# Reordering the two half-tiles of block-local attention in a fused attention and feed-forward kernel

## The diff under test

The loop over halves is cut into four local functions with unchanged bodies: `attn_A` (scores, softmax, diagonals), `attn_T` (transpose and copy to `attnT`), `attn_O` (value product and copy to `aoT`) and `wout_st` (output projection and residual). They are then called in a new order, which is the program order of every engine. Before, it was A(0,0), A(0,1), T(0,0), O(0,0), T(0,1), O(0,1), wout(0), and the same for half 1. The instructions, tiles and PSUM spaces are the same.

```diff
-                for st in range(2):
-                    for hh in range(2):
+                def attn_A(st, hh):
+                    for hh in (hh,):
...
-                    for hh in range(2):
+                def attn_T(st, hh):
+                    for hh in (hh,):
...
+                def attn_O(st, hh):
+                    for hh in (hh,):
+                        eo = hh * 1024
                         bank = hh
...
+                def wout_st(st):
                     w = P.acq("ps23") + [("ve", mil["aoT", t, st, 1]), ("sc", mil["bcast"]), ("sp3", mil["rwout"])]
...
+                attn_A(0, 0)
+                attn_A(0, 1)
+                attn_T(0, 0)
+                attn_T(0, 1)
+                attn_O(0, 0)
+                attn_A(1, 0)
+                attn_O(0, 1)
+                attn_A(1, 1)
+                wout_st(0)
+                attn_T(1, 0)
+                attn_T(1, 1)
+                attn_O(1, 0)
+                attn_O(1, 1)
+                wout_st(1)
```

## The computation

```python
x = _layernorm(x + _L0_attn_ref(x, W_qkv, b_qkv, W_out, b_out))
x = _layernorm(x + _L0_ffn_ref(x, w_gate, w_up, w_down))
# attention (16 heads of 64, blocks of 64 tokens)
qkv = x @ W_qkv.T + b_qkv            # q is scaled by 64 ** -0.5
attn = softmax(einsum('bhnld,bhnmd->bhnlm', qb, kb), axis=-1)
out = einsum('bhnlm,bhnmd->bhnld', attn, vb)
out @ W_out.T + b_out
# feed-forward (hidden 3072)
h = silu(x @ wg.T) * (x @ wu.T)
h @ wd.T
```

## Baseline

| what | value |
|---|---|
| time, median of 2 runs | 2863.29 us (2840.75 and 2885.82) |
| the profiled execution's own time | 2834.62 us |
| its span (slowest core) | 2833.1 us |
| TensorE matmul busy | 2028.2 us (72%) |
| VectorE busy | 803.0 us (28%) |
| ScalarE busy | 467.6 us (17%) |
| granted TensorE clock, mean of a core | 0.805 to 0.812 of full speed |
| TensorE waiting for `attnT` at the value product | 157.1 us |
| TensorE waiting for the diagonals at the transpose | 55.3 us |
| TensorE waiting for `aoT` at the output projection | 30.3 us |

### One profiled run, no edit

How to read it: one execution, slowest core, us unless ns; L and a number is a source line. 1 busy time by engine, 2 the same in 40 slices (tenths; PEclk the granted TensorE clock), 3 DMA queues, 4 the chain that set the end, 5 groups by cost and what they waited for, 6 DMA issues and landing times.

```text
span 2833.1 us, 27251 instructions; the slowest of 8 cores (2817.9 to 2833.1 us)
## 1 busy us (share of the span) xinstructions
PE 2028.2 (72%) x10560; PEld 1014.5 (36%) x10560; DVE 803.0 (28%) x1282; ACT 467.6 (17%) x867; POOL 66.8 (2%) x111
## 2 busy tenths in 40 slices
PE   1656259557897659857797659966697578976696
PEld 1433123224443334324443325423443244433342
DVE  2443001143213341143213341043322432133421
ACT  0121101012211212111211212011210112112110
POOL 2000000100000000000000000000000000000000
PEclk9966679957897769967898669967798678977698
DMA  9999974700241004410152003510053002520043
GB/s 175 168 110 142 237 210 118 186 22 16 82 148 67 31 15 122 131 45 16 50 159 89 15 30 90 156 38 30 15 156 114 27 16 72 152 74 16 2 132 104
DMA packets 258830, 253.55 MB, mean 89 GB/s; under 512 B 88608, under 2 KB 221744, under 8 KB 258128
## 3 DMA queue, kind: packets, MB, share of 16 engines
q1 hardware_dynamic: 216576, 121.65, 17.1%
q0 software_dynamic: 19280, 86.11, 13.6%
q10 hardware_dynamic: 22848, 44.05, 4.8%
HBM read 216.13 MB, written 56.62 MB: 96 GB/s over the span
## 4 chain that ended last, share of the span: by engine, by line
PE 56%; DVE 16%; SPq 9%; DMA 9%; issue 3%; ACT 3%; another core or an unknown queue 3%; DVEq 0%; ACTq 0%; POOL 0%; POOLq 0%
PE ps L763 23%; PE ps L389 8%; PE ps L818 7%; SPq L289 7%; PE ps L574 6%; DMA wdb<-wdT_s 4%; PE ps L423 3%; DVE attnT L538 2%; DVE diag L508 2%; DMA wdb<-wd_nat 2%; DVE stats L491 2%; PE ps L472 2%; PE ps L466 2%; SPq L263 1%
## 5 line engine op out<-in xcount | busy, mean ns | idle before, releaser
L763 PE MATMUL ps<-x1T,wgu 128*128 128x512 bf16 x3072 | 671.0, 382 | 82.1 <-DMA wgu<-wuT_s 80.6
L763 PEld LDWEIGHTS ps<-x1T,wgu 128*128 128x128 bf16 x3072 | 301.9, 98 | 448.5 <-issue 91.9
L818 PE MATMUL ps<-wdb,hT 128*128 128x512 bf16 x1536 | 348.5, 384 | 59.8 <-DMA wdb<-wdT_s 26.6
L781 DVE TENSOR_TENSOR hT<-silu,ps 128x512 bf16<-128x512 bf16 x192 | 131.9, 687 | 742.5 <-PE ps L763 618.1
L389 PE MATMUL ps<-xT,RWqkv 128*128 128x256 bf16 x2048 | 261.1, 295 | 23.7 <-DVE xT L371 23.6
L818 PEld LDWEIGHTS ps<-wdb,hT 128*128 128x128 bf16 x1536 | 146.4, 98 | 261.9 <-issue 102.2
L389 PEld LDWEIGHTS ps<-xT,RWqkv 128*128 128x128 bf16 x2048 | 202.8, 105 | 81.7 <-issue 27.4
L574 PE MATMUL ps<-RWout,aoT 128*128 128x512 bf16 x512 | 189.5, 537 | 30.3 <-DVE aoT L563 30.3
L423 PE MATMUL ps<-RWqkv,xT 128*128 128x512 bf16 x512 | 146.4, 438 | 83.2 <-DVE vtok L435 56.2
L775 ACT ACTIVATE silu<-ps 128x512 bf16<-128x512 f32 x192 | 114.6, 597 | 521.3 <-PE ps L763 521.2
L397 ACT ACTIVATE qkT<-ps,bqkvT_s 128x256 bf16<-128x256 f32 x256 | 121.5, 474 | 397.8 <-PE ps L389 397.8
(11 more groups left out here) (71 smaller groups left out, 1177.0 us busy)
## 6 DMA issues: line engine op xcount, KB each, us to landing
wgu<-wgT_s SPq DMA_DIRECT2D x64, 768.0 KB, 5.0
wgu<-wuT_s SPq DMA_DIRECT2D x64, 768.0 KB, 7.0
wdb<-wdT_s ACTq DMA_DIRECT2D x84, 512.0 KB, 3.6
xf<-x POOLq DMA_DIRECT2D x16, 1024.0 KB, 5.4
y<-x POOLq DMA_DIRECT2D x16, 1024.0 KB, 5.6
x<-wqkv POOLq DMA_DIRECT2D x24, 512.0 KB, 9.9
wg_nat<-wg POOLq DMA_DIRECT2D x1, 6144.0 KB, 63.4
wu_nat<-wu POOLq DMA_DIRECT2D x1, 6144.0 KB, 121.4
```

The costliest lines, as they stand in the source:

```text
L763: P.do("tensor", lambda tn, wi=wi, k=k, mi_=mi_, boff=boff, pair=pair: tn.matmul(pair[:, wi * 512:(wi + 1) * 512], wgu[:, boff + wi * (KCH ...
L781: P.do("vector", lambda v, m=m, pair=pair: v.tensor_tensor(hT[:, m * 512:(m + 1) * 512], silu2[:, (m % 2) * 512:(m % 2 + 1) * 512], pair[: ...
L818: P.do("tensor", lambda tn, m=m, l=l, half=half, wslot=wslot, coff=coff: tn.matmul(psl[l][:, half * 512:(half + 1) * 512], hT[:, m * 512 + ...
```

## A guess before measuring

TensorE was taken to be bound in attention by a chain of short steps, no engine full. Waits of 14.5 us a tile falling to 8.0 saved 6.4, times fourteen 90 us, from 2840.75 to 2751 us; predicted 2750 us, range 2705 to 2795.

## Timing with the edit

Change in run time: -3.5%.

The changed kernel took 2740.57 us (median of 11 runs) against 2836.63 us (10 runs) for the kernel before. The ratio is 0.9646, 95% interval [0.9625, 0.9668]; it is taken over runs in which no die was disturbed, so it is a little lower than the ratio of the two medians. The profiled execution took 2736.76 us, and its span fell from 2833.1 to 2735.2 us, by 97.9 us. Lines after L521 have moved: the transpose is now L530, the value product L559, the projection L579, its residual addition L591, the gate and up matmuls L783.

The account below looks back on a forecast made before the run.

Parts of the forecast that it names:

- a chain of small steps on three engines: Attention, before the change: TensorE is held from scores to output projection with no engine full, waiting about 14.5 us a tile.
- 8.0 us a tile: Attention, after the change: TensorE waits left by walking two queues, against 14.5 us before, so 6.4 us saved per tile.
- half 0, first transpose: Attention, half 0: TensorE still waits about 2.0 us for its first diagonals.
- half 0, second transpose: Attention, half 0: TensorE waits 2.2 us for the second diagonals.
- half 0, projection: Before half 0's output projection: 1.4 us wait, its last aoT copy standing behind half 1's first diagonals on VectorE.
- half 1, first value product: Attention, half 1: TensorE waits about 0.8 us, because the residual addition goes ahead of attnT.
- half 1, second value product: Attention, half 1: TensorE waits 0.6 us here.
- half 1, projection: Before half 1's output projection: TensorE waits 0.94 us, as for the last aoT copy before the change.
- The first two tiles: Of 16 tiles, these come before the 78.4 us wait for prepared weights, which should swallow their gain.
- 14 tiles of 6.4 us: Attention in the tiles that count: the saving summed to 90 us, taken from 2840.75 us to give 2751 us.
- The route to slower: Earlier feed-forward meets weight transfers, returning 90 us; projections keep their first eight matmuls' pace; about 2880 us; chance of slower 0.02.
- some ten microseconds to faster projections: Output projection: left at 3.57 us for its first eight matmuls; a higher starting clock was upside of about this size.

## Looking back

### Why the prediction was right

**The cause.** Predicted were 2750 us, 2705 to 2795; measured are 2740.57 us. The kernel became 3.5% faster (ratio 0.9646, [0.9625, 0.9668]) because TensorE waits less inside attention: its waits for the diagonals, for `attnT` and for `aoT` fell from 242.7 to 136.5 us over 16 tiles, 6.6 us a tile, while its busy time in the whole span, which became 97.9 us shorter, changed by only 7.6 us. No instruction was saved. Two things share the gain. With only the transposes moved ahead of the products inside each half, the kernel took 2768.25 us (ratio 0.9742); with only half 1's softmax put among half 0's products, 2763.89 us (0.9719).

**What bounds attention.** The prediction held that a chain of small steps on three engines, and no full engine, holds TensorE there, with 14.5 us of waits a tile. Right: the waits of the whole trace give 242.7 / 16 = 15.2 us.

**What is left of the waits.** It walked the queues to 8.0 us a tile. One tile of the changed kernel shows 8.24 us and the whole trace 136.5 / 16 = 8.5 us:

| wait in front of | predicted us | measured us |
|---|---|---|
| half 0, first transpose | 2.0 | 1.28 |
| half 0, second transpose | 2.2 | 2.39 |
| half 0, projection | 1.4 | 1.24 |
| half 1, first value product | 0.8 | 1.68 |
| half 1, second value product | 0.6 | 0.71 |
| half 1, projection | 0.94 | 0.94 |

In this tile two terms were off, by 0.7 us one way and 0.9 us the other, and that the total is met so closely is luck. The first of them is within the spread of the tiles: over the whole trace the 32 waits for diagonals average 63.4 / 32 = 1.98 us, where 2.0 and 2.2 us were predicted. The 0.8 us were wrong in earnest, but cost nothing. VectorE sets when that product may start (its residual addition, then the copy); the two transposes before it took 1.07 us together, at a granted clock of 1.00 right behind the projection, while one alone had taken 1.01 us before, at 0.50, so TensorE came to the wait earlier and stayed in it longer. The term for half 0's projection was tested: with half 1's first softmax moved behind both products, that wait vanished (the projection's waits fell from 35.1 us, 32 times, to 15.1 us, 16 times) and the kernel took 2729.59 us (0.9607, [0.9579, 0.9635], against 0.9646, so the step in time itself is not clear of noise).

**The first two tiles.** The prediction left their gain out, because a 78.4 us wait for prepared weights follows them. Right: in the changed kernel that wait is 98.2 us and the feed-forward stage starts at 387.3 us, against 385.6 us before. With the old order kept in these two tiles the kernel took 2742.88 us (0.9657), and the wait was 79.7 us.

**The sum.** Predicted were 14 tiles of 6.4 us, 90 us (14.5 less 8.0 is nearer 6.5, which changes the sum by 1 us). Measured are 93 us from waits (106.2 us times 14/16), and 97.9 us between the two profiled spans. Another 4 us of the distance to the forecast are its starting point, 2840.75 us from two runs where ten gave 2836.63 us. The route to slower, that the earlier feed-forward stage runs into its later weight transfers and gives all back, did not come: apart from the first stage, the gate and up matmuls hardly wait (104.2 us in all, 98.2 of it once). Nor did all projections keep the pace of their first eight matmuls, 3.57 / 8 = 0.45 us each: the 512 took 179.5 us, 0.35 us each.

**What the sum did not see.** The prediction left the matmuls at their present speed and allowed some ten microseconds to faster projections. Those ten came, but so did larger terms, up and down. Rows of the whole trace (busy us, mean ns of one, idle before), projection and the first of the two score lines, in the kernel before:

```profile
L574 PE MATMUL ps<-RWout,aoT 128*128 128x512 bf16 x512 | 189.5, 537 | 30.3 <-DVE aoT L563 30.3
L466 PE MATMUL ps<-qkT 64*128 64x128 bf16 x512 | 123.2, 241 | 0.0
```

and in the changed kernel:

```profile
L579 PE MATMUL ps<-RWout,aoT 128*128 128x512 bf16 x512 | 179.5, 514 | 35.1 <-DVE aoT L567 35.1
L466 PE MATMUL ps<-qkT 64*128 64x128 bf16 x512 | 134.5, 263 | 0.0
```

The projections took 10.0 us less, the transposes 16.0 us (65.5 to 49.5) and the value products 7.2 us (41.5 to 34.3), while the two score lines together took 22.7 us more (246.2 to 268.9). That these largely cancel is why a sum with unchanged matmuls fits; the prediction had no reason for it, so this much is luck.

Denser work thus did not simply raise the clock. In the changed kernel half 1's scores run among small products and waits at a granted clock of 0.50, 1.2 GHz; with the transposes moved inside each half only, they follow the projection and run at 1.00, 2.4 GHz, for their first 2.5 us. The windows (busy us of each engine and count, then PEclk, the granted clock). Changed kernel, half 1's two score groups:

```profile
671.90:675.20 3.30, 3.30 (x16) 1.53 (x16) 1.16 (x2) 0.00 (x0) 0.00 (x0) 0.50 0.00 0
675.90:679.30 3.40, 3.40 (x18) 1.57 (x16) 2.01 (x6) 1.00 (x3) 0.00 (x0) 0.50 0.00 0
```

With the transposes moved inside each half only, the same two groups:

```profile
669.50:672.00 2.50, 2.50 (x18) 1.44 (x17) 1.23 (x1) 0.00 (x0) 0.00 (x0) 1.00 0.00 0
672.00:674.60 2.60, 2.60 (x17) 1.45 (x16) 1.22 (x1) 1.03 (x1) 0.00 (x0) 0.87 0.00 0
```

The kernel before lies between; in this tile its scores, too, follow a projection, but reach the lower level sooner:

```profile
1241.97:1244.00 2.03, 2.03 (x14) 1.19 (x13) 1.23 (x1) 0.00 (x0) 0.00 (x0) 0.97 0.00 0
1244.30:1248.20 3.90, 3.90 (x19) 1.79 (x18) 1.47 (x3) 1.44 (x3) 0.00 (x0) 0.50 0.00 0
```

The same scores take 6.7 us in the changed kernel and 5.1 us with the transposes moved alone.

Busy time also tells why the two parts of the change do not add up. Alone they saved about 73 and 80 us, together 100 us (0.0258, 0.0281 and 0.0354 of 2836.6 us), so 53 us are missing. Waits are 15 us of them (123.6 less 106.2 us, times 14/16), busy time of TensorE is 32 us: it was 25.9 us less than before with the transposes moved alone, 14.1 us less with half 1's softmax moved alone, and only 7.6 us less with both. By line, most of that is the projection (13.3, 14.0 and 10.0 us less) and the query and key matmuls (L389: 6.6 and 9.6 us less, with both 0.2 us more). Why these two ran faster in the two halfway orders was not tried.

The clock is not the main cause of the gain. The mean granted clock of the slowest core did rise, from 0.809 to 0.829, but all that the matmuls had of it is 7.6 of 97.9 us. The kernel with only the transposes moved had the same mean, 0.829, and is slower by a hundredth (0.9742 against 0.9646). The Trainium skill, page "TensorE: Matmul & The Clock Gate", section "Part 1: The HAM clock gate", gives the engine two levels, 1.2 GHz when idle and 2.4 GHz when busy; the trace agrees that there are these two, 0.50 and 1.00, and it shows that matmuls back to back can still run at the lower one, 3.30 us busy of 3.30 us at 0.50.

### What to carry to other kernels

Where one engine waits in a chain of short steps and another independent piece of the same work exists, write down each engine's queue in program order and walk it with durations from the profile. Here the sum of the waits that were left came out as 8.0 us a tile where 8.5 us were measured, with one single term off by 0.9 us, and the walk also showed the copy that ends up behind the wrong instruction. Count only the repetitions that end the time: here two tiles of 16 gave their gain to a weight transfer that follows. And look again at the durations of the matmuls that were moved: here the same 16 scores took 2.5 us behind a projection and 3.3 us among small products.

### What the runs showed of the hardware that was not expected

The clock of TensorE changed within one attention stage, and an order that cuts waits can leave matmuls at the lower level. A group of 16 score matmuls of half 1 took 3.3 to 3.4 us at a granted clock of 0.50 in the changed kernel, among small products, and 2.5 to 2.6 us at 1.00 and 0.87 behind a projection, in the kernel that only moves the transposes inside each half. Against the kernel before, the score lines cost 22.7 us more in the whole trace, 1.4 us a tile, a fifth of the 6.6 us that the waits saved.

The fall needs no wait right before it. Half 0's scores of the same tile follow matmuls of 512 columns without a gap and start at the upper level (659.44), yet slow down 2.7 us later; the last wait before that, 1.48 us, had ended 7.0 us earlier:

```profile
661.96 0.23 PE L466 MATMUL ps<-qkT 64*128 64x128 bf16 x1
662.12 0.28 PE L472 MATMUL ps<-augcS 4*128 4x128 bf16 x1
```

Before this point they start every 0.158 us, behind it every 0.217 us: half the clock cost these matmuls 37% more time, not a factor of two. What brings the clock down in such a run was not tried.
